# A feature-interaction tower on eight cores: gathers paced by products, products ahead of sums in every slot

## The chip, the cores and the metric

The kernel runs on all 8 cores of one Trainium2 chip. Each core works alone on an eighth of the batch (256 of 2048 rows) and there is no traffic between cores. The metric is the device time of the slowest core in microseconds (us).

## The reference, cut to what matters

Rows of 39 embedding tables are gathered, two "compressed interaction" layers form products of features, and a small dense network ends it:

```
e   = stack([tbl_f[ids[:, f]] for f in range(39)])      # (B, 39, 16)
z0  = e[b,h,d] * e[b,m,d]                                # 39 x 39 pairs
y0  = relu(W0 @ z0 + b0)                                 # 128 maps per row and d
h   = y0[:, :64];  direct0 = y0[:, 64:]
z1  = h[b,h,d] * e[b,m,d]                                # 64 x 39 pairs
y1  = relu(W1 @ z1 + b1)                                 # 128 maps
z   = sum over d of [direct0, y1]
out = relu(relu([z, dense_ctx] @ W_top1 + b1) @ W_top2 + b2) @ W_top3
```

## The kernel before, in words

**Tiles.** A core's 256 rows are cut into nine tiles: tile 0 of 16 rows, tiles 1 to 7 of 32, tile 8 of 16. With the 16 dimensions a tile has 512 columns (256 for tiles 0 and 8). Work comes in *jobs*, two chunks of 128 contracted rows each. Layer 0 of a tile is the jobs q0 to q3 (*sums*): TensorE adds pairs of feature rows of `xt` by a selection matrix into the PSUM buffers `bb` (`broadcast`), ScalarE squares them into `z` (`squares`), and TensorE multiplies by the layer's weights and accumulates in one PSUM bank `y0p` (`weigh`). Layer 1 is the jobs p0 to p9 (*products*): VectorE multiplies `xm` (features, spread over partitions by DMA) with `y2` (the hidden maps, spread by one matmul `spread` for jobs p0 to p4 and one for p5 to p9), and TensorE accumulates them in the one PSUM bank `y1p`. ScalarE empties these banks with `layer0_out` (to `yhl` and `r0`) and `layer1_out` (to `r1`).

A *whole* job is weighed as float32, four passes of 0.43 us together; a *split* job is cut into a high part `zh` (ScalarE, line 569 for products, 506 for squares) and a low part `zl` (VectorE or GpSimd, line 359) and takes six short matmuls.

**Slots.** The program is a static software pipeline. Slot t holds the products of tile t, the sums of tile t+1 and, at the mark x0, the feature rows `xt` of tile t+2 (`x_high` on ScalarE, then `x_low` on VectorE or, for late tiles, GpSimd). The list `ORDER` gives the order of jobs in a slot for every engine; each engine walks it on its own and waits on semaphores. TensorE weighs a job 5 jobs later than it broadcasts (`LAG`; 3 in slot 0). VectorE may run ahead by the 9 buffers of `z`. Some steps hang on a place in the list: ScalarE runs `layer1_out(t - 1)` at place 5 of slot t (`Y1_AT`), after whatever it has for the job there, and `layer0_out(t + 1)` at `Y0_AT`.

**Features.** GpSimd gathers a tile's features in 10 indirect DMAs (5 for tiles 0 and 8) to `xg`. SyncE stores them to a DRAM scratch `feature_rows` (`store`), waits, reads them back with features on partitions into `xf` (`fetch`), and spreads them into `xm` (`load`, 2.5 MB for a full tile, not before the last product of tile t-2). Tiles 0 and 1 are instead *turned*: their `xf` comes straight from `xg` by one DMA per gather. The first 25 gathers (three tiles) are issued at once; the ten of tile t+3 then follow the products of slot t, each after a wait on `s_prod`.

Of the kernel before, what the change touches and what calls it, by code (L numbers as in the profile page):

```python
# [59 lines left out]
ORDER = [("q", 0), ("q", 1), ("p", 0), ("p", 1), ("q", 2), ("p", 2), ("q", 3), ("p", 3), ("p", 4),  # L60
         ("x", 0), ("p", 5), ("p", 6), ("p", 7), ("p", 8), ("p", 9)]

AHEAD = [("p", 0), ("p", 1), ("p", 2)]
ORDER_FIRST = AHEAD + [job for job in ORDER if job not in AHEAD]
# [6 lines left out]
GATHER_AHEAD = 3  # L71
GATHERS_AT = (0, 0, 1, 1, 2, 3, 4, 5, 6, 7)
POOL_FROM = 2
POOL_LOW = POOL_LATE = [("p", 3), ("p", 7)]
POOL_LAST = [("p", 1), ("p", 4), ("p", 7)]
X_POOL = 6
# [13 lines left out]
TURNED = 2  # L90
W1_HALVES = (slice(0, NP1 // 2), slice(NP1 // 2, NP1))
TURN_AT = (4,)
# [3 lines left out]
Y0_AT = ORDER.index(LAST_Q) + LAG + 1  # L96
Y1_AT = 5
X_LOW_AT = ORDER.index(("x", 0)) + 3
# [21 lines left out]
def order(t):  # L120
    return ORDER_FIRST if t == 0 else ORDER


def load_parts(u):
    return ((0, 2), (2, NG1)) if u == 0 else ((0, 4), (4, NG1)) if u == 1 else ((0, NG1),)
# [14 lines left out]
ZJ = [(t, job) for t in range(-1, NT) for job in order(t) if job[0] != "x" and tile_of(t, job) is not None]  # L140
# [77 lines left out]
def dlrm_cin_tower(nc, table, idx_d, qa_d, qb_d, w1_d, sel_d, pairs_d, b0_d, b1_d,  # L218
                   t1_d, bt1_d, t2_d, bt2_d, t3_d, dense_d, xtile, out):
    with ExitStack() as ctx:  # L220
# [148 lines left out]
        def _(sp):  # L369
# [63 lines left out]
            load(NT - 1)  # L433
# [6 lines left out]
        def _(pool):  # L440
# [10 lines left out]
            for u in range(GATHER_AHEAD):  # L451
# [3 lines left out]
            done = 0  # L455
            for t in range(NT):
                for n, job in enumerate(order(t)):
                    if job[0] == "p" and t + GATHER_AHEAD < NT and job[1] in GATHERS_AT:

                        pool.wait_ge(s_prod, N_PROD[t, job])  # L460
                        for g in range(NG[t + GATHER_AHEAD]):
                            if GATHERS_AT[g] == job[1]:
                                gather(t + GATHER_AHEAD, g)
                    if n == X_LOW_AT and X_POOL <= t + 2 < NT:

                        pool.wait_ge(s_lo_p, done)
                        x_low(pool, t + 2)
                        pool.wait_ge(s_xt, t + 3)
# [11 lines left out]
        def _(act):  # L480
# [80 lines left out]
            for t in range(NT):  # L561
                for n, job in enumerate(order(t)):
# [28 lines left out]
        def _(dve):  # L591
# [57 lines left out]
            for t in range(NT):  # L649
                for n, job in enumerate(order(t)):  # L650
# [37 lines left out]
        def _(pe):  # L688
# [199 lines left out]
```

## Time and profile before

| what | value |
|---|---|
| median of 3 runs | 251.35 us (249.18 to 253.56) |
| the profiled execution, own time | 249.67 us |
| its span on the slowest core (core 2) | 247.9 us |
| spans of the eight cores | 239.6 to 247.9 us |
| TensorE busy on core 2 | 211.0 us, 85% of the span |
| VectorE / ScalarE / GpSimd busy | 156.4 / 96.5 / 121.0 us |
| DMA | 26.89 MB, 108 GB/s mean |

A busy share is the time in which the profile shows an instruction on the engine; the chain that ended last is followed back from the last instruction through what released each step. 75% of it lies on TensorE, 9% is put down to "another core or an unknown queue".

### The profile page before, as it was taken

To read this page: it belongs to the slowest core of one execution; us is meant where nothing else is said; L and a number is where in the kernel's file an instruction comes from. 1 tells how busy PE (TensorE), PEld (TensorE's weight loads), DVE (VectorE), ACT (ScalarE), POOL (GpSimd) and SP (SyncE) were. 2 spreads that over 40 slices of the span, in tenths; PEclk is the share of its full clock that TensorE was granted. 3 is DMA by queue.
4 is the path that set the end of the run, shared out by engine and by line. 5 is a ranking of instruction groups with operands and counts; after the bars stand their busy time and mean duration, and the time that the engine had idled before them with its cause. 6 is when DMAs were issued, how large, how long until landed. Compare 5 with 4: busy or idle time off the path is not lost.

```text
span 247.9 us, 2161 instructions; the slowest of 8 cores (239.6 to 247.9 us)
## 1 busy us (share of the span) xinstructions
PE 211.0 (85%) x720; PEld 132.6 (54%) x720; DVE 156.4 (63%) x168; ACT 96.5 (39%) x134; POOL 121.0 (49%) x103
## 2 busy tenths in 40 slices
PE   0228116569999999999999999999999999998996
PEld 0217105336744545566466646655665566566985
DVE  2133207034795398789967886886698669957802
ACT  2127021052522425345635635364535344424612
POOL 3778775504385067817883888478004301603300
PEclk9999755759999999999999999999999999999999
DMA  6484746671389958953694589289859995000000
GB/s 126 115 230 102 132 89 115 108 169 18 45 118 189 262 55 117 209 101 51 147 207 67 61 199 189 39 73 195 159 57 109 198 186 96 3 0 0 0 0 4
DMA packets 29546, 26.89 MB, mean 108 GB/s; under 512 B 15292, under 2 KB 19444, under 8 KB 29534
## 3 DMA queue, kind: packets, MB, share of 16 engines
q1 hardware_dynamic: 26542, 24.64, 54.6%
q0 software_dynamic: 2560, 0.66, 3.8%
q10 hardware_dynamic: 432, 1.45, 1.8%
q8 instruction: 6, 0.10, 0.2%
q14 instruction: 6, 0.05, 0.1%
HBM read 25.96 MB, written 0.66 MB: 107 GB/s over the span
## 4 chain that ended last, share of the span: by engine, by line
PE 75%; another core or an unknown queue 9%; ACT 4%; DVE 4%; DMA 3%; issue 2%; POOL 1%; SPq 1%; ACTq 0%
PE y1p L725 32%; PE y0p L725 12%; PE y1p L742 5%; PE y1p L735 5%; PE y1p L736 5%; PE bb L697 5%; DMA qb<-in_qb 3%; DVE z L604 2%; ACT z L503 2%; PE y L706 1%; PE y0p L763 1%; PE bb L777 1%; ACT ph L541 1%; PE y0p L735 1%
## 5 line engine op out<-in xcount | busy, mean ns | idle before, releaser
L443 POOL DMA_INDIRECT xg<-in_table,idx x80 | 83.2, 1040 | 60.7 <-DVE z L604 41.9
L604 DVE TENSOR_TENSOR z<-xm,y 128x1024 f32<-128x1024 f32 (+1 forms) x90 | 95.7, 1098 | 15.3 <-PE y L706 11.1
L725 PE MATMUL y1p<-z,w1s 128*128 128x512 f32 (+1 forms) x232 | 98.5, 557 | 0.7 <-ACT r L524 0.7
L725 PEld LDWEIGHTS y1p<-z,w1s 128*128 128x128 f32 x232 | 44.9, 195 | 35.6 <-issue 30.4
L359 POOL TENSOR_TENSOR zl<-z,zh 128x1024 fp32r<-128x1024 f32 (+1 forms) x15 | 33.0, 2200 | 45.8 <-ACT zh L569 45.5
L503 ACT ACTIVATE z<-bb 128x1024 f32<-128x1024 f32 (+2 forms) x35 | 28.5, 838 | 51.0 <-PE bb L697 37.1
L569 ACT ACTIVATE zh<-z 128x1024 fp32r<-128x1024 f32 (+1 forms) x32 | 30.3, 951 | 35.1 <-DVE z L604 35.1
L697 PE MATMUL bb<-xt,sel 103*128 103x512 f32 (+1 forms) x61 | 29.3, 558 | 13.7 <-DVE xt L365 8.4
L725 PE MATMUL y0p<-z,qw 128*128 128x512 f32 (+1 forms) x84 | 38.1, 589 | 0.0
L359 DVE TENSOR_TENSOR zl<-z,zh 128x1024 fp32r<-128x1024 f32 (+1 forms) x23 | 26.0, 1132 | 6.2 <-ACT zh L569 6.2
L725 PEld LDWEIGHTS y0p<-z,qw 128*128 128x128 f32 x84 | 18.0, 216 | 15.1 <-issue 12.6
L697 PEld LDWEIGHTS bb<-xt,sel 103*128 103x128 f32 x61 | 12.6, 215 | 24.0 <-issue 17.2
L735 PE MATMUL y1p<-zh,ph 128*128 128x512 f32 (+1 forms) x64 | 24.5, 389 | 0.0
L611 DVE TENSOR_TENSOR yhl<-r,yhl 64x512 fp32r<-64x512 f32 (+1 forms) x9 | 9.0, 999 | 24.1 <-ACT r L518 19.0
L736 PE MATMUL y1p<-zh,pl 128*128 128x512 f32 (+1 forms) x64 | 23.1, 366 | 0.0
L706 PE MATMUL y<-yhl,sel 128*128 128x512 f32 (+1 forms) x18 | 10.3, 582 | 9.8 <-issue 9.8
L517 ACT ACTIVATE yhl<-y0p,bias 64x512 fp32r<-64x512 f32 (+1 forms) x9 | 5.7, 636 | 33.0 <-PE y0p L732 16.1
L742 PE MATMUL y1p<-zl,ph 128*128 128x512 f32 (+1 forms) x64 | 18.4, 369 | 0.0
L356 DVE TENSOR_TENSOR zh<-z,zh 32x512 fp32r<-32x512 f32 (+1 forms) x9 | 5.6, 624 | 17.4 <-ACT zh L506 14.2
L735 PEld LDWEIGHTS y1p<-zh,ph 128*128 128x128 f32 x64 | 12.0, 188 | 5.2 <-issue 3.3
L736 PEld LDWEIGHTS y1p<-zh,pl 128*128 128x128 f32 x64 | 12.1, 189 | 2.4 <-issue 0.5
L742 PEld LDWEIGHTS y1p<-zl,ph 128*128 128x128 f32 x64 | 11.5, 188 | 2.1
(63 smaller groups left out, 127.7 us busy)
## 6 DMA issues: line engine op xcount, KB each, us to landing
xm<-feature_rows SPq DMA_DIRECT2D x24, 640.0 KB, 15.7
xm<-feature_rows SPq DMA_DIRECT2D x8, 256.0 KB
xm<-feature_rows SPq DMA_DIRECT2D x4, 384.0 KB
xg<-in_table,idx POOLq DMA_INDIRECT x80
w1s<-in_w ACTq DMA_DIRECT2D x2, 640.0 KB
xm<-feature_rows SPq DMA_DIRECT2D x4, 320.0 KB, 6.7
feature_rows<-xg SPq DMA_DIRECT2D x7, 80.0 KB
t1s<-in_t SPq DMA_DIRECT2D x1, 512.0 KB
```

Source lines behind the costliest of these rows:

```text
L359: engine.tensor_tensor(zl[to], z[at], zh[to].bitcast(F32), ALU.subtract).then_inc(s_lo, 1)
L443: pool.indirect_dma_start(xg[:, k, :], None, table, bass.IndirectOffsetOnAxis(idx[:, k:k + 1], 0))\
L503: last = act.activation(z[at], added, ACT.Square)
L569: act.activation(zh[split_used((t, job))], z[used((t, job))], ACT.Copy).then_inc(s_hi, 1)
L604: dve.tensor_tensor(z[at], xm[:, t % 2, 2 * j:2 * j + 2, c], y2[:, v, c].unsqueeze(1).to_broadcast([P, 2, cols(t)]), ALU.mult).then_inc(s_ ...
L611: dve.tensor_tensor(yhl[direct, c], r0[hidden, c], yhl[hidden, c].bitcast(F32), ALU.subtract)\
L697: mm = pe.matmul(sums(t, job)[:, j, 0:cols(u)], sel[0:KX, c * P:(c + 1) * P], xt[:, u % NX, 0:cols(u)], start=True, stop=True)
L706: pe.matmul(y2[:, v, 0:cols(u)], sel[:, (NQ + v) * P:(NQ + v + 1) * P], yhl[:, 0:cols(u)], start=True, stop=True).then_inc(s_y2, 1)
L725: mm = pe.matmul(y[:, c0], (qw if job[0] == "q" else w1s)[r, c, :], z[r, k, k0, c0], start=(c == 0), stop=(job[0] == "p" and c == NP1 - 1))
L735: pe.matmul(y[:, c0], wh[r, c, :], zh[r, ks, k0, c0], start=(c == 0), stop=False)
L736: pe.matmul(y[:, c0], wl[r, c, :], zh[r, ks, k0, c0], start=False, stop=False)
L742: mm = pe.matmul(y[:, c0], wh[r, c, :], zl[r, ks, k0, c0], start=False, stop=(job[0] == "p" and c == NP1 - 1))
```

## The change

The order of jobs in a slot is another: three products first, then sums between products, and the feature rows of tile t+2 (x0) last instead of at place 9. The first slot has no order of its own any more. Tile 1 is stored and fetched like the later ones and only tile 0 is turned. 15 gathers are issued at once; the other 65 come 10 in slot 0 and 12 in each later slot, after products given by a table. SyncE issues `load(u)` right behind `fetch(u)`, where it issued `load(u - 1)` before, and `x_low` is always on VectorE. Of the sums q2 is now split and of the products p9 is whole.

```diff
-ORDER = [("q", 0), ("q", 1), ("p", 0), ("p", 1), ("q", 2), ("p", 2), ("q", 3), ("p", 3), ("p", 4),
-         ("x", 0), ("p", 5), ("p", 6), ("p", 7), ("p", 8), ("p", 9)]
-
-AHEAD = [("p", 0), ("p", 1), ("p", 2)]
-ORDER_FIRST = AHEAD + [job for job in ORDER if job not in AHEAD]
+ORDER = [("p", 0), ("p", 1), ("p", 2), ("q", 0), ("q", 1), ("p", 3), ("q", 2), ("p", 4), ("q", 3),
+         ("p", 5), ("p", 6), ("p", 7), ("p", 8), ("p", 9), ("x", 0)]
...
-GATHER_AHEAD = 3
-GATHERS_AT = (0, 0, 1, 1, 2, 3, 4, 5, 6, 7)
+FIRST_GATHERED = 2
+GATHERS_PER_SLOT = (10,) + (12,) * (NT - 1)
+GATHERS_AT = {10: (0, 0, 1, 2, 3, 4, 4, 5, 6, 7), 12: (0, 1, 2, 2, 3, 4, 5, 5, 6, 7, 8, 9)}
...
-WHOLE = WHOLE_LATE = [("q", 0), ("q", 2), ("p", 0), ("p", 1), ("p", 2), ("p", 4), ("p", 6), ("p", 8)]
+WHOLE = [("q", 0), ("p", 0), ("p", 1), ("p", 2), ("p", 4), ("p", 6), ("p", 8), ("p", 9)]
...
-TURNED = 2
+TURNED = 1
...
-Y0_AT = ORDER.index(LAST_Q) + LAG + 1
+Y0_AT = ORDER.index(LAST_Q) + LAG
 Y1_AT = 5
-X_LOW_AT = ORDER.index(("x", 0)) + 3
+X_LOW_AT = ORDER.index(("x", 0))
+X_SECOND_AT = 2
...
             turn(0, range(NG[0]))
             store(0)
-            turn(1, range(TURN_AT[0]))
             sp.wait_ge(s_store[0], 16)
             load(0)
-            turn(1, range(TURN_AT[0], NG[1]))
-            store(1)
-            sp.wait_ge(s_store[1], 16)
-            load(1, (0,))
-            for u in range(2, NT):
+            for u in range(1, NT):
                 store(u)
                 sp.wait_ge(s_store[u % 2], 16 * (u // 2 + 1))
                 fetch(u)
-                load(u - 1, (1,) if u == 2 else (0, 1))
+                load(u)
...
-            for u in range(GATHER_AHEAD):
+            for u in range(FIRST_GATHERED):
                 for g in range(NG[u]):
                     gather(u, g)
 
-            done = 0
+            paced = [(u, g) for u in range(FIRST_GATHERED, NT) for g in range(NG[u])]
             for t in range(NT):
-                for n, job in enumerate(order(t)):
-                    if job[0] == "p" and t + GATHER_AHEAD < NT and job[1] in GATHERS_AT:
+                now = paced[:GATHERS_PER_SLOT[t]]
+                paced = paced[GATHERS_PER_SLOT[t]:]
+                for n, job in enumerate(ORDER):
+                    if job[0] == "p" and now:
 
                         pool.wait_ge(s_prod, N_PROD[t, job])
-                        for g in range(NG[t + GATHER_AHEAD]):
-                            if GATHERS_AT[g] == job[1]:
-                                gather(t + GATHER_AHEAD, g)
...
+                        for ug, at in zip(now, GATHERS_AT[GATHERS_PER_SLOT[t]]):
+                            if at == job[1]:
+                                gather(*ug)
...
-                        if t == n == 0:
+                        if t == 0 and n == X_SECOND_AT:
                             x_low(dve, 1)
...
-                    if n == X_LOW_AT and t + 2 < min(NT, X_POOL):
-                        x_low(dve, t + 2)
                     if n == Y_LOW_AT and t + 1 < NT:
                         y_low(t + 1)
+                    if n == X_LOW_AT and t + 2 < NT:
+                        x_low(dve, t + 2)
```

Three places show what moves. The first is ScalarE at the passage from one full slot to the next, before. Line 503 squares a sum to `z`, 506 and 569 write high parts, 490 is `x_high`, 517 and 518 are `layer0_out`, 524 is `layer1_out`; `s_bcast` and `s_main` come from TensorE, `s_prod` from VectorE.

```order
L517 ACTIVATE yhl<-y0p,bias0 64x512 [waits s_ylo,s_red0,s_y2,s_main]
L518 ACTIVATE r0<-y0p,bias0 128x512
L569 ACTIVATE zh<-z 128x1024 [waits s_main,s_prod]
L503 ACTIVATE z<-bb 128x1024 [waits s_main,s_bcast] x2
L506 ACTIVATE zh<-bb 128x1024 [waits s_main]
L503 ACTIVATE z<-bb 128x1024 [waits s_main,s_bcast]
L524 ACTIVATE r1<-y1p,bias1 128x512 [waits s_red1,s_main]
L503 ACTIVATE z<-bb 128x512 [waits s_main,s_bcast]
```

The same stretch of ScalarE now (487, 490, 553, 474, 501, 502 and 508 are the same statements in the same roles).

```order
L501 ACTIVATE yhl<-y0p,bias0 64x512 [waits s_ylo,s_red0,s_y2,s_main]
L502 ACTIVATE r0<-y0p,bias0 128x512
L474 ACTIVATE xt<-xf 39x512 [waits s_bcast,s_xf0]
L487 ACTIVATE z<-bb 128x1024 [waits s_main,s_bcast] x2
L490 ACTIVATE zh<-bb 128x1024 [waits s_main]
L553 ACTIVATE zh<-z 128x1024 [waits s_main,s_prod]
L508 ACTIVATE r1<-y1p,bias1 128x512 [waits s_red1,s_main]
L487 ACTIVATE z<-bb 128x1024 [waits s_main,s_bcast]
L490 ACTIVATE zh<-bb 128x1024 [waits s_main]
```

`layer1_out` now stands behind the squares of q0 and q1, the high part of q1 and the high part of the product p3; the square of q2 now follows it.

The second place is TensorE at the same passage, now. The row of `bb` with two matmuls is the sum q1; the rows of `y1p` behind it are the whole product p9 of the old tile; after the spread to `y2` follows p0 of the new tile.

```order
L681 MATMUL bb<-xt,sel 128x512 [waits s_hi]
L681 MATMUL bb<-xt,sel 128x512
L709 MATMUL y1p<-z,w1s 128x512 [waits s_prod]
L709 MATMUL y1p<-z,w1s 128x512
L690 MATMUL y2<-yhl,sel 128x512 [waits s_prod,s_ylo]
L709 MATMUL y1p<-z,w1s 128x512 [waits s_prod,s_r1]
L709 MATMUL y1p<-z,w1s 128x512
```

Before, the last product of a tile, split, was followed by the spread and by the jobs q0 and q1 on `y0p`; p0, the first job that waits for `s_r1`, came behind these.

The third place is VectorE at the end of slot 0 and the start of slot 1, now. Line 588 makes products, 349 the low part of the rest sum q3, 595 the low part of `yhl`, 600 a reduction, 358 is `x_low`.

```order
L588 TENSOR_TENSOR z<-xm,y2 128x2x256 [waits s_y2,s_main]
L588 TENSOR_TENSOR z<-xm,y2 128x2x256 [waits s_main]
L349 TENSOR_TENSOR zh<-z,zh 32x512 [waits s_hi]
L588 TENSOR_TENSOR z<-xm,y2 128x2x256 [waits s_main] x3
L595 TENSOR_TENSOR yhl<-r0,yhl 64x512 [waits s_r0]
L600 TENSOR_REDUCE htb<-r0 64x32 [waits s_r0]
L358 TENSOR_TENSOR xt<-xf,xt 39x512 [waits s_xhi]
L588 TENSOR_TENSOR z<-xm,y2 128x1024 [waits s_y2,s_main,s_load1_0]
```

`x_low` of tile 2 stood among the products of slot 0 before; it is now the last step of the slot, behind p5, p6, the low part of q3, p7, p8, p9 and the two steps on `r0`.

## Rows read from the trace of the kernel before

**Rows 1.** Cores: span, mean granted TensorE clock.
```profile
core 2: 247.9 us, clock 0.949
core 4: 239.6 us, clock 0.969
core 6: 245.3 us, clock 0.963
```

**Rows 2.** TensorE by stretch, core 2: length, busy, instructions, clock, DMA share, GB/s.
```profile
35.00:60.00 25.00, 16.26 (x38) 0.66 0.57 116
160.00:180.00 20.00, 20.00 (x64) 1.00 0.83 137
```

**Rows 3.** Chain that ended last, core 2: start, length, what.
```profile
59.41 3.46 PE y1p L725 x16
112.95 0.46 PE bb L697 x2
115.03 1.72 PE y0p L725 x4
...
138.09 1.72 PE y0p L725 x4
225.24 0.48 PE y1p L742 x2
```

**Rows 4.** Timeline, core 2: start, length, engine, line, idle before and releaser.
```profile
113.44 1.03 ACT L503 ACTIVATE z<-bb 128x1024 f32<-128x1024 f32 x1 [0.97 <-PE bb L697]
117.99 1.06 ACT L569 ACTIVATE zh<-z 128x1024 fp32r<-128x1024 f32 x1
118.94 0.62 ACT L490 ACTIVATE xt<-xf 39x512 fp32r<-39x512 f32 x1
119.12 3.48 DVE L604 TENSOR_TENSOR z<-xm,y 128x1024 f32<-128x1024 f32 x3
225.74 0.69 ACT L524 ACTIVATE r<-y1p,bias 128x512 f32<-128x512 f32 x1 [2.47 <-PE y1p L742]
226.48 1.13 PE L725 MATMUL y1p<-z,w1s 128*128 128x256 f32 x4 [0.66 <-ACT r L524]
```

**Rows 5.** Timeline, core 2: gather, store and fetch behind product p7, slot 0.
```profile
57.97 0.95 POOL L443 DMA_INDIRECT xg<-in_table,idx  x1 [0.30 <-issue]
60.35 0.38 SPq L392 DMA_DIRECT2D feature_rows<-xg  x1
63.59 0.31 SPq L398 DMA_DIRECT2D xf<-feature_rows  x1
```

**Rows 6.** Timeline, core 4: a fetch, its landing, `x_high`, `x_low`, a short product.
```profile
44.05 0.32 SPq L398 DMA_DIRECT2D xf<-feature_rows  x1
46.40 0.63 ACT L490 ACTIVATE xt<-xf 39x512 fp32r<-39x512 f32 x1 [5.51 <-DMA xf<-feature_rows]
47.07 0.70 DVE L365 TENSOR_TENSOR xt<-xf,xt 39x512 fp32r<-39x512 f32 x1 [3.54 <-ACT xt L490]
47.80 0.69 DVE L604 TENSOR_TENSOR z<-xm,y 128x512 f32<-128x512 f32 x1
```

**Rows 7.** Timeline, core 4, slot 2: a late load and TensorE behind it.
```profile
80.09 2.35 DVE L604 TENSOR_TENSOR z<-xm,y 128x1024 f32<-128x1024 f32 x2 [11.17 <-DMA xm<-feature_rows]
83.63 0.73 PE L742 MATMUL y0p<-zl,qh 128*128 128x512 f32 x2 [3.01 <-DVE zl L359]
84.19 5.29 PE L725 MATMUL y1p<-z,w1s 128*128 128x512 f32 x8
```

**Rows 8.** TensorE by stretch, core 6 (columns as in Rows 2).
```profile
90.00:95.00 5.00, 5.00 (x8) 0.58 0.86 133
```

**Rows 9.** Timeline, start: ScalarE of core 2, then of core 4.
```profile
34.31 0.47 ACT L517 ACTIVATE yhl<-y0p,bias 64x256 fp32r<-64x256 f32 x1 [9.73 <-remote]
35.04 0.62 ACT L490 ACTIVATE xt<-xf 39x512 fp32r<-39x512 f32 x1
...
25.57 0.47 ACT L517 ACTIVATE yhl<-y0p,bias 64x256 fp32r<-64x256 f32 x1 [0.38 <-PE y0p L732]
```

More of the change, by code:

```diff
@@ L89 @@
 NX = 3
-TURNED = 2
+TURNED = 1
 W1_HALVES = (slice(0, NP1 // 2), slice(NP1 // 2, NP1))
-TURN_AT = (4,)
 Y_LOW_AT = 13
@@ L117, in chunks @@
     return [NQ - 1] if job == LAST_Q else [2 * n, 2 * n + 1]
-def order(t):
-    return ORDER_FIRST if t == 0 else ORDER
 def load_parts(u):
-    return ((0, 2), (2, NG1)) if u == 0 else ((0, 4), (4, NG1)) if u == 1 else ((0, NG1),)
+    return ((0, 2), (2, NG1)) if u == 0 else ((0, NG1),)
 def parts(job):
@@ L136, in tile_of @@
     return u if 0 <= u < NT else None
-ZJ = [(t, job) for t in range(-1, NT) for job in order(t) if job[0] != "x" and tile_of(t, job) is not None]
+ZJ = [(t, job) for t in range(-1, NT) for job in ORDER if job[0] != "x" and tile_of(t, job) is not None]
 HEAD = [tj for tj in ZJ if tj[0] < 0]
@@ L151, in count_upto, with by_slot @@
     return out
-def by_slot(t, early, first, late, last):
-    return early if t < POOL_FROM else first if t < NT - GATHER_AHEAD else late if t < NT - 1 else last
+def by_slot(t, early, middle, last):
+    return early if t < POOL_FROM else middle if t < NT - 1 else last
 def whole(t, job):
-    return job in (WHOLE_HEAD if t < 0 else by_slot(t, WHOLE_EARLY, WHOLE, WHOLE_LATE, WHOLE_LAST))
+    return job in (WHOLE_HEAD if t < 0 else by_slot(t, WHOLE_EARLY, WHOLE, WHOLE_LAST))
 def on_pool(t, job):
-    return job in by_slot(t, [], POOL_LOW, POOL_LATE, POOL_LAST) and not whole(t, job)
+    return job in by_slot(t, [], POOL_LOW, POOL_LAST) and not whole(t, job)
 def has_low(t, job):
@@ L395, in fetch, with load @@
             def fetch(u):
-                sp.wait_ge(s_xt, u - 1)
+                if u >= 2:
+                    sp.wait_ge(s_xt, u - 1)
                 sp.dma_start(xf[:, u % 2, 0:cols(u)], rows(u).rearrange("(f s) d -> f (s d)", f=FPAD)[0:F, :])\
                   .then_inc(s_xf[u % 2], 16)
-            def load(u, chosen=(0, 1)):
+            def load(u):
                 if u >= 2:
@@ L405, in load @@
                 for part, (g0, g1) in enumerate(load_parts(u)):
-                    for m in range(XG) if part in chosen else ():
+                    for m in range(XG):
                         one = rows(u).rearrange("(g m s) d -> m g (s d)", g=NG1, m=XG)[m:m + 1, g0:g1, :]
@@ L432, in _ @@
                     sp.dma_start(bt2s[:, :], bt2_d).then_inc(s_top, 16)
-            load(NT - 1)
             for part, columns in enumerate((slice(0, EARLY), slice(EARLY, B))):
@@ L450, in _ @@
             pool.wait_ge(s_index, 1)
-            for u in range(GATHER_AHEAD):
+            for u in range(FIRST_GATHERED):
                 for g in range(NG[u]):
                     gather(u, g)
-            done = 0
+            paced = [(u, g) for u in range(FIRST_GATHERED, NT) for g in range(NG[u])]
             for t in range(NT):
-                for n, job in enumerate(order(t)):
-                    if job[0] == "p" and t + GATHER_AHEAD < NT and job[1] in GATHERS_AT:
+                now = paced[:GATHERS_PER_SLOT[t]]
+                paced = paced[GATHERS_PER_SLOT[t]:]
+                for n, job in enumerate(ORDER):
+                    if job[0] == "p" and now:
                         pool.wait_ge(s_prod, N_PROD[t, job])
-                        for g in range(NG[t + GATHER_AHEAD]):
-                            if GATHERS_AT[g] == job[1]:
-                                gather(t + GATHER_AHEAD, g)
[L464 to L468, printed above, removed]
+                        for ug, at in zip(now, GATHERS_AT[GATHERS_PER_SLOT[t]]):
+                            if at == job[1]:
+                                gather(*ug)
                     if tile_of(t, job) is not None and on_pool(t, job):
                         split_low(pool, t, job, s_lo_p)
-                        done = N_LO_P[t, job]
             for u in range(TURNED):
@@ L561, in _ @@
             for t in range(NT):
-                for n, job in enumerate(order(t)):
+                for n, job in enumerate(ORDER):
                     u = tile_of(t, job)
@@ L649, in _ @@
             for t in range(NT):
-                for n, job in enumerate(order(t)):
+                for n, job in enumerate(ORDER):
                     if job[0] != "x" and tile_of(t, job) is not None:
@@ L791, in _ @@
                 if i < len(ZJ):
-                    t, n = ZJ[i][0], order(ZJ[i][0]).index(ZJ[i][1])
+                    t, n = ZJ[i][0], ORDER.index(ZJ[i][1])
                     for v in range(NV):
```

3 lines of the change are left out of this document (1 added, 2 removed).

## The prediction

> **What bounds the kernel now.** I read the cores first [rows 1]: core 2 of die 0 is the slowest with 247.9 us, core 4 of die 1 needs 239.6. Then TensorE by stretch [rows 2]: on core 2 it is 16.3 us busy of 25 between 35 and 60 us, at a mean granted clock of 0.66 of 2.4 GHz, and from about 60 us on it has no gap. Third the chain of waits [rows 3]: it runs along TensorE, and a full slot lasts from 115.03 to 138.09, 23.06 us, at both ends of which stands the sum q0 being weighed. So whatever makes TensorE wait once a slot adds in full, and what makes another engine faster in the middle adds nothing. Last the timeline [rows 4]: near 226 us there is the one place where a job on `y1p` follows the last job of the older tile directly, because the last slot has no sums. TensorE waits there 0.66 us for line 524.
>
> **The handover of `y1p`.** TensorE's work is what it was: per slot as many split and whole jobs (q2 for p9). Its order is not. p0 of a tile needs the bank that p9 of the older tile fills, with the emptying on ScalarE between. Before, q0 and q1 on `y0p`, 3.1 us, stand between them. Now only the spread does, 0.23 us. The bare price: the last matmuls of p9 end at 225.72 in the chain (225.24 + 0.48 [rows 3]), `layer1_out` starts at 225.74, and p0's four matmuls start at 226.48 and last 1.13 us [rows 4] instead of 0.86 (3.46 for 16, [rows 3]), so they are 1.01 us later than line 524's start. Less the spread this is 0.8 us.
>
> But ScalarE is not free at that moment. In its new order it must first square q0 and q1, write q1's high part and p3's high part. Let b be the end of the sum q1 on TensorE. A square starts 0.03 us after its sum (112.95 + 0.46 against 113.44). It and the high part each take 1.02 and the product's high part 1.06, of which about 0.1 overlaps with the next step (117.99 + 1.06 against 118.94) [rows 3, 4]. Hence `layer1_out` starts at b + 0.03 + 0.92 + 0.92 + 0.95 = b + 2.8, p0 at b + 3.8. TensorE is ready for p0 at b + 1.72 (p9, whole) + 0.23 = b + 1.95. **Wait: 1.85 us.** p3's product is no later than this needs: four products of 1.14 us (3.48 for 3) from the spread of p0 on end 5.1 us after that spread starts, while TensorE needs 4.3 us from there to b; so it is ready at b + 0.8 and ScalarE wants it at b + 1.9.
>
> Slots 2 to 6 pay it: 5 x 1.85 = 9.25. In slot 7 the sums are half as wide, the squares take 0.5 each, and the wait is 1.05. Slot 1 has no high parts and a half-size product before it: ScalarE comes at b + 0.94, its step is 0.47, the wait 0.63. Slot 8 waited before. **Sum 10.9 us.** Its bounds: the 0.8 us everywhere instead gives 5; another 1.06 us for a high part that comes late in each full slot gives 16.
>
> **The features of tile 2.** Before, they are gathered at once and are in `xt` long before slot 1. Now their last gather waits for product p7 of slot 0, and VectorE makes p7 only after the low part of q3, which waits for q3's sum and square. From the end of q3's sum: square and high part 1.1, low part and p7 0.7 each (2.5, say 2.7 with hand-offs), 0.3 + 0.95 for the gather, 1.4 from its end to the store (58.92 to 60.35), 2.4 to 3.2 from store to fetch (3.24 on core 2 [rows 5]; the lower end is what the fetch itself takes), 2.35 to landing, 1.4 for `x_high` and `x_low` [rows 6], 0.1 to TensorE: 11.6 to 12.4. TensorE's work in that time is q2, four short products before the spread and one after it (0.86 each), q3 and the spread: 1.72 + 5 x 0.86 + 0.47 = 6.5. So it waits 5.1 to 5.9 us near the spread and the first sum of slot 1; as a first matmul's load may overlap I take **5.3**. Bounds: 3 if gather and store land faster with the queue empty; 8 if they share it with the load of tile 1, 2.5 MB, now issued right behind tile 1's fetch. Tile 3 has the same shape in slot 1, but with full products: from q3's sum to its own first sum there are 14 us of TensorE work against the same 12, so nothing. Tiles 4 to 8 are gathered earlier and earlier in the slot (after p5, p4, p2, p1, p5 of which the last has most of a slot to spare).
>
> **The clock.** On core 4, 3.0 us of waiting are followed by eight matmuls in 5.29 us where they take 3.46 to 3.6 [rows 3, 7]; on core 6 the clock is 0.58 over the 5 us behind a longer wait, 2.1 us lost [rows 8]. After 5.3 us of waiting I add **1.7**; bounds 0 and 3.4, the loss of core 4 twice. The wait of 0.66 us on core 2 was followed by normal matmuls, so for the handovers I add nothing.
>
> **The rest.** Turning tile 1 costs SyncE ten DMAs; they go and a fetch comes. On core 2 this is worth nothing: ScalarE comes to tile 1's `x_high` at 35.04 without having waited for data, after 9.73 us which the profile puts down to a remote releaser [rows 9]. Bounds -1 and +4 (store, then fetch, 2.4 + 2.35, if they are late). `load(u)` is not later: it waits for the last product of tile u-2 as before and needs some 16 us, against 25 until it is read; the table loads for the top network move behind `load(3)`. This spares core 4 its late load in slot 2, 3.0 + 1.7 us [rows 7], and core 2, which had no such wait, nothing. GpSimd loses three `x_low` and VectorE gains them, beside its 17 us of work in a slot of 25: covered by TensorE; without that cover 0.7 us each. The 65 paced gathers take 1.25 us each on GpSimd, 15 us in a slot, and nobody waits for them except in slots 0 and 1.
>
> **Sum.** The profiled execution took 249.67 us, on core 2. 249.67 + 10.9 + 5.3 + 1.7 = **267.6 us**. The median of the runs is 251.35, 0.7% higher, so the same sum from it is 269.3; I keep 267.6, as most of the rivals lie below.
>
> **Against two rules.** The row at 226 us shows 0.66 us lost by a single handover. The Trainium skill, "TensorE: Matmul & The Clock Gate", section "HAM oscillation — how this bites in real kernels", reports that adding double-buffered PSUM to a small matmul kernel gave no further gain; by it the handovers are free and the sum would be 256.7. The row speaks against it, and the order of ScalarE more so. The clock stayed up after that 0.66 us. "Perfetto Trace Analysis", section "Matmul Optimizations", in the Trainium skill, says that the engine scales its power by utilisation, so matmuls should run back to back; by it each new wait could cost clock as well, and the sum would be rival 3's.
>
> **Rivals.**
> 1. *The waits at the start vanish (not slower).* All cores of die 0 lose time at the start with ScalarE idle for a releaser that the trace does not name, 9.73 us on core 2 at one step, where core 4 has 0.38 [rows 9]. If the ten turning DMAs and the ten extra gathers are what holds it up, the change removes them, and the slowest core is one like core 6: 245.3 [rows 1], less its late load with the clock after it (7.4, worked out as core 4's 4.7 and a second 2.7 of the longer wait and the slower clock [rows 8]), less 1 for an earlier start, plus 17.9, plus 1.8 around the span: 256.6, and 252.6 if tile 2's wait shrinks to 3 and no clock is lost. I take 254.5, 1.3% above 251.35. It decides from the point where die 0 saves 12 us. For it: the stalls lie where those DMAs are. Against: three waits of core 2 lie in different places, some after the turning.
> 2. *A cheaper handover.* ScalarE is reached by TensorE earlier than I think, or the features of tile 2 are ready in time: 249.67 + 5 + 5.3 + 1.7 = 261.7, or 249.67 + 10.9 = 260.6; 261.
> 3. *The clock falls at each passage.* 1.7 us more at seven of them: 279.5.
> 4. *Free handovers*, or another order on the chip than the list says: 249.67 + 5.3 + 1.7 = 256.7.
>
> **How the numbers follow.** Forecast 0.50 (263 to 272 with its bounds), rival 1 0.16, rival 2 0.18, rival 3 0.07, rival 4 0.04; 0.05 remains for cases that I don't see, most of them faster. The range is 254 to 273: below it lies less than half of rival 1 and the unseen cases, above it rival 3 and the last of the forecast's own tail. A measurement tells about 2% from no change, 246.3 to 256.4 us. Faster needs rival 1 and rival 4 together: 0.04. Within 2%: most of rival 1 and part of rival 4, 0.12. Slower: 0.84.
>
> **What would show it.** Right: the period of a full slot 24.9 instead of 23.06; TensorE's first matmul of `y1p` in each slot waiting 1.8 us for the step that writes `r`, with the high part of p3 directly before it on ScalarE; a wait of 5 us for `xt` at the start of slot 1, followed by a low clock. Wrong: TensorE busy without gap from 70 to 210 us (the handover is covered), no idle time before the first sum of slot 1 (tile 2 in time), or a start on die 0 that looks like core 4's (rival 1).

## The result, and the profile after

The changed kernel takes **276.0 us** (median of 4 runs, 271.1 to 280.9) against 250.3 us for the kernel before on the same chip (median of 4 runs). In some runs, whatever the kernel, the cores of one die show a lower clock and end later; all comparisons leave such runs out, two of these four among them, and kernels 5 to 8 below have no ratio because no run of the kernel before was left in their set. The ratio is **1.085, 95% interval 1.077 to 1.094**: slower. The profiled run took 271.3 us, and the others like it 271.1 and 271.2. Against the 249.67 us of the profiled run before, from which the forecast of 267.6 was summed, that is 21.6 us more; 17.9 were forecast.

The cores, first view to read, as for [rows 1]: span and mean granted clock.

```profile
core 0: 267.6 us, clock 0.920
core 1: 258.1 us, clock 0.944
core 2: 259.6 us, clock 0.952
core 3: 269.5 us, clock 0.946
core 4: 267.9 us, clock 0.926
core 5: 257.4 us, clock 0.955
core 6: 255.2 us, clock 0.965
core 7: 264.4 us, clock 0.940
```

Two groups stand there: four cores at 255 to 260 us, four at 264 to 270. They don't follow the dies. They follow the pairs 0/1, 2/3, 4/5 and 6/7: one core of each pair is slow. The same holds in the two other runs of 271 us, once with the same four and once with 0, 2, 4 and 6 (265.0 to 269.4 us, their partners 254.3 to 255.5). The slowest core was core 2 and is core 3.

The page of core 3, the costliest groups (line, engine, output <- inputs, count | busy, mean ns | idle before, and what ended most of it):

```profile
L709 PE MATMUL y1p<-z,w1s 128*128 128x512 f32 (+2 forms) x256 | 112.9, 572 | 9.7 <-ACT r L508 9.6
L681 PE MATMUL bb<-xt,sel 103*128 103x512 f32 (+1 forms) x61 | 31.2, 588 | 31.4 <-DVE xt L358 23.9
L474 ACT ACTIVATE xt<-xf 39x512 fp32r<-39x512 f32 (+1 forms) x9 | 5.2, 577 | 33.9 <-DMA xf<-feature_rows 28.7
```

TensorE is idle 9.6 us before matmuls of `y1p`, for the step that writes `r`, and 23.9 us before sums, for `xt`. Behind the second number stands the third: ScalarE waits 28.7 us for fetched features.

**The handovers.** TensorE on core 2, the first matmuls of `y1p` in slots 2 to 4 (start, length, engine, line, operation [idle before <- releaser]):

```profile
94.31 1.99 PE L709 MATMUL y1p<-z,w1s 128*128 128x512 f32 x4 [1.59 <-ACT r L508]
119.28 1.99 PE L709 MATMUL y1p<-z,w1s 128*128 128x512 f32 x4 [1.59 <-ACT r L508]
144.24 1.99 PE L709 MATMUL y1p<-z,w1s 128*128 128x512 f32 x4 [1.59 <-ACT r L508]
```

The period, from one handover to the next, is 24.96 us where a full slot was 23.06 [rows 3]. ScalarE before the second of them:

```profile
113.58 1.02 ACT L487 ACTIVATE z<-bb 128x1024 f32<-128x1024 f32 x1 [1.84 <-PE bb L681]
115.76 1.02 ACT L487 ACTIVATE z<-bb 128x1024 f32<-128x1024 f32 x1 [1.16 <-PE bb L681]
116.68 1.02 ACT L490 ACTIVATE zh<-bb 128x1024 fp32r<-128x1024 f32 x1
117.58 1.06 ACT L553 ACTIVATE zh<-z 128x1024 fp32r<-128x1024 f32 x1
118.53 0.69 ACT L508 ACTIVATE r<-y1p,bias 128x512 f32<-128x512 f32 x1
```

The second square ends a sum; its high part, p3's high part and the write of `r` follow without a gap, 115.76 + 2.77 = 118.53. That is the chain the forecast wrote out, b + 2.8, with b the end of the sum q1.

**The features.** Idle time of TensorE before the first sum of a slot, core 3:

```profile
38.81 1.19 PE L681 MATMUL bb<-xt,sel 103*128 103x512 f32 x2 [9.55 <-DVE xt L358]
63.90 1.19 PE L681 MATMUL bb<-xt,sel 103*128 103x512 f32 x2 [8.37 <-DVE xt L358]
121.30 1.19 PE L681 MATMUL bb<-xt,sel 103*128 103x512 f32 x2 [5.97 <-DVE xt L358]
```

The rows are tiles 1, 2 and 4. Two matmuls take 1.19 us after each, in place of 0.70 after short waits: the clock is low. Tile 2's wait is on all eight cores (5.55 to 8.37 us). Tile 4's is on four: 3.72 on core 0, 5.97 on core 3, 2.88 on core 4, 3.81 on core 7, just the cores of the slow group. On core 3 the handovers on either side of it are 129.20 - 96.58 = 32.62 us apart, 7.66 more than a period.

The chain of waits of core 3 shows what lies ahead of the waits for tiles 2 and 4 (start, length, what):

```profile
51.24 5.54 DMA xg<-in_table,idx
56.80 2.37 DMA feature_rows<-xg
59.18 3.19 DMA xf<-feature_rows
...
104.88 5.39 DMA xg<-in_table,idx
110.29 2.41 DMA feature_rows<-xg
112.71 7.07 DMA xf<-feature_rows
```

The last gather of tile 2 is handed over at 51.24 + 0.94 = 52.18 and its store goes out at 56.80, 4.6 us later; the forecast took 1.4. And the fetch of tile 4 takes 7.07 us where one took 2.35 [rows 6].

**Where the 21.6 us are.** Take the spread just ahead of the first job that TensorE weighs for slot 2 as a mark. The rows are core 2 before, core 2 after and core 3 after, then core 2 after at the same place of slot 8:

```profile
91.18 0.80 PE L706 MATMUL y<-yhl,sel 128*128 128x512 f32 x1
91.92 0.80 PE L690 MATMUL y<-yhl,sel 128*128 128x512 f32 x1
94.19 0.80 PE L690 MATMUL y<-yhl,sel 128*128 128x512 f32 x1
236.83 0.68 PE L690 MATMUL y<-yhl,sel 128*128 128x256 f32 x1
```

The whole start, with tile 2's wait in it, costs core 2 0.7 us and puts core 3 3.0 us behind core 2 before. The rest: 247.9 + 3.0 + 7.7 (tile 4) = 258.6, and 269.5 is 10.9 more. That remainder can be measured by itself on core 2, which has no wait for tile 4. From the mark of slot 2 to that of slot 8 it takes 134.4 us before (to 225.54) and 144.9 after, 10.6 more, and the end behind it 22.4 and 22.8. These are the handovers.

The small cost of the start is a balance of two large ones. On die 1, which had no stalls at the start to lose, the same mark moves from 76.9 to 80.8 us before to 87.6 to 94.0 after, 7.6 to 17.1 us later from core to core.

### The profile page after: what moved, and what is told of

The parts are those of the page before. It is cut to its first block, busy times and chain, and to the rows that moved or that the text cites. A ratio compares the mean times of both kernels' runs of the same rounds, so it can differ in the third digit from the quotient of the medians.

```text
span 269.5 us, 2130 instructions; the slowest of 8 cores (255.2 to 269.5 us)
## 1 busy us (share of the span) xinstructions
PE 213.7 (79%) x720; PEld 131.6 (49%) x720; DVE 154.3 (57%) x171; ACT 96.0 (36%) x134; POOL 113.8 (42%) x100
## 4 chain that ended last, share of the span: by engine, by line
PE 64%; DMA 15%; ACT 7%; POOL 6%; issue 6%; DVE 2%; SPq 0%; ACTq 0%
PE y1p L709 32%; DMA xg<-in_table,idx 7%; PE y0p L709 6%; POOL xg L431 6%; PE bb L681 6%; DMA xf<-feature_rows 5%; PE y1p L719 3%; PE y1p L726 3%; PE y1p L720 3%; ACT zh L553 2%; ACT r L508 2%; ACT zh L490 2%; DMA feature_rows<-xg 2%; PE y0p L719 2%; PE y0p L726 2%
## 5 line engine op out<-in xcount | busy, mean ns | idle before, releaser
L709 PE MATMUL y1p<-z,w1s 128*128 128x512 f32 (+2 forms) x256 | 112.9, 572 | 9.7 <-ACT r L508 9.6
L709 PEld LDWEIGHTS y1p<-z,w1s 128*128 128x128 f32 (+1 forms) x256 | 50.0, 199 | 51.5 <-issue 32.0
L681 PE MATMUL bb<-xt,sel 103*128 103x512 f32 (+1 forms) x61 | 31.2, 588 | 31.4 <-DVE xt L358 23.9
L553 ACT ACTIVATE zh<-z 128x1024 fp32r<-128x1024 f32 (+1 forms) x26 | 24.0, 928 | 16.0 <-DVE z L588 14.1
L709 PE MATMUL y0p<-z,qw 128*128 128x512 f32 (+1 forms) x60 | 25.3, 557 | 0.0
L719 PE MATMUL y1p<-zh,ph 128*128 128x512 f32 (+2 forms) x52 | 19.0, 372 | 0.0
L720 PE MATMUL y1p<-zh,pl 128*128 128x512 f32 (+2 forms) x52 | 18.4, 361 | 0.0
L474 ACT ACTIVATE xt<-xf 39x512 fp32r<-39x512 f32 (+1 forms) x9 | 5.2, 577 | 33.9 <-DMA xf<-feature_rows 28.7
L709 PEld LDWEIGHTS y0p<-z,qw 128*128 128x128 f32 x60 | 12.1, 205 | 9.4 <-issue 8.2
L490 ACT ACTIVATE zh<-bb 128x1024 fp32r<-128x1024 f32 (+2 forms) x21 | 16.3, 775 | 0.0
L595 DVE TENSOR_TENSOR yhl<-r,yhl 64x512 fp32r<-64x512 f32 (+1 forms) x9 | 5.6, 626 | 16.8 <-ACT r L502 16.7
L726 PE MATMUL y1p<-zl,ph 128*128 128x512 f32 (+2 forms) x52 | 14.6, 362 | 0.0
L719 PEld LDWEIGHTS y1p<-zh,ph 128*128 128x128 f32 (+1 forms) x52 | 9.8, 189 | 4.4 <-issue 3.3
```

Source lines behind the costliest of these rows:

```text
L490: last = act.activation(zh[split_used((t, job))], added, ACT.Square)
L553: act.activation(zh[split_used((t, job))], z[used((t, job))], ACT.Copy).then_inc(s_hi, 1)
L681: mm = pe.matmul(sums(t, job)[:, j, 0:cols(u)], sel[0:KX, c * P:(c + 1) * P], xt[:, u % NX, 0:cols(u)], start=True, stop=True)
L709: mm = pe.matmul(y[:, c0], (qw if job[0] == "q" else w1s)[r, c, :], z[r, k, k0, c0], start=(c == 0), stop=(job[0] == "p" and c == NP1 - 1))
L719: pe.matmul(y[:, c0], wh[r, c, :], zh[r, ks, k0, c0], start=(c == 0), stop=False)
L720: pe.matmul(y[:, c0], wl[r, c, :], zh[r, ks, k0, c0], start=False, stop=False)
```

## The experiments

Each ratio is to the kernel before, timed on the same chip. "Under the change" is the distance from the changed kernel's 271.2 us, which was timed in another set, so a difference of 1 or 2 us is no more than the intervals of the ratios allow. One execution of each kernel was profiled.

**1. The order alone.** The changed order of jobs, with the feature path of before.

```diff
-FIRST_GATHERED = 2
-GATHERS_PER_SLOT = (10,) + (12,) * (NT - 1)
+FIRST_GATHERED = 3
+GATHERS_PER_SLOT = (10,) * 5 + (5,) + (0,) * 3
...
-TURNED = 1
+TURNED = 2
...
+            turn(1, range(TURN_AT[0]))
...
-                load(u)
+                load(u - 1, (1,) if u == 2 else (0, 1))
```

> The changed kernel's order of jobs and split list, with the feature path of the kernel before (three tiles gathered at once, tiles 0 and 1 turned, load(u - 1) behind fetch(u)). If the handover of y1p and the feature path cost separately, this has the handovers alone: a full slot of 24.95 us instead of 23.06, TensorE's waits for layer1_out 9.6 us in seven or eight places, no wait for xt after slot 0, and 250.3 + 10.9 = 261 us. If the order is the whole loss and the feature path only moves waits about: 268 us or more. If the handovers cost only where the feature path is late: under 254 us.

Measured: 261.95 us, ratio 1.041 (1.034 to 1.047), some 10.3 us more than before. After slot 0 no core waits over 0.2 us for `xt`. Core 1 of it:

```profile
62.83 0.70 PE L687 MATMUL bb<-xt,sel 103*128 103x512 f32 x2 [0.16 <-DVE xt L359]
92.87 1.98 PE L715 MATMUL y1p<-z,w1s 128*128 128x512 f32 x4 [1.59 <-ACT r L514]
117.83 1.98 PE L715 MATMUL y1p<-z,w1s 128*128 128x512 f32 x4 [1.59 <-ACT r L514]
```

So the handovers are worth what the forecast gave them, 10.9, within the interval. On die 1 another wait grew: TensorE stands 7.4 to 14.6 us for the same step in slot 2, longest on core 7, the slowest of this run (264.0 us). Behind it VectorE stood for the load of tile 2, the late load of [rows 7]:

```profile
88.55 4.62 DVE L594 TENSOR_TENSOR z<-xm,y 128x1024 f32<-128x1024 f32 x4 [14.85 <-DMA xm<-feature_rows]
```

In the new order the products that need it come ahead of the slot's sums, so TensorE stands longer for it than before (2.7 to 4.3 us on these cores). This profiled run took 265.9 us, the longest of five; in the other four, 261.7 to 262.1 us, core 7 needs 254.9 to 259.3 and the slowest core is always on die 0. The 10.3 us are die 0's.

**2. Three tiles ahead.** The changed kernel, tile 2's ten gathers issued at once.

```diff
-FIRST_GATHERED = 2
+FIRST_GATHERED = 3
```

> The changed kernel with 25 instead of 15 gathers issued at once, so that every paced gather comes one tile earlier. If the waits for xt in slot 1 (6 to 8.4 us) and slot 2 (3 to 6 us on four cores) come from gathers that are issued too late, both go: 271.3 less about 8 and less about 8 on the slowest cores, 254 to 261 us. If the fetch is late because the DMA queue is full of xm, the wait in slot 2 stays and the time is 263 to 266 us.

Measured: 263.8 us, ratio 1.050 (1.041 to 1.059), 7.4 us under the change. Tile 2's wait is gone on die 0 and 2.5 to 3.7 us on die 1; tile 4's is left on one core (1.77). But ScalarE on die 0 again stands at the start for a releaser that the trace does not name, core 1:

```profile
40.46 0.47 ACT L501 ACTIVATE yhl<-y0p,bias 64x256 fp32r<-64x256 f32 x1 [14.54 <-remote]
```

These are the waits of [rows 9]. In the changed kernel die 0 has none. Tile 1 is stored and fetched in both, so it isn't the turning DMAs that bring them: the only difference is when tiles 2 and later are gathered. The time lies above the 254 to 261 expected although the waits for `xt` went: what they gave back, the start took. (263 to 266 had been named for a late fetch, which is not what the trace shows.)

**3. `r` written one job sooner on ScalarE.**

```diff
-Y1_AT = 5
+Y1_AT = 4
```

with VectorE's use of `r` left in its place.

> The changed kernel with layer1_out at place 4 of ScalarE's list, behind the high part of q1 and ahead of the high part of p3. If the queue on ScalarE sizes the handover, it starts 0.95 us sooner in slots 2 to 7, TensorE's wait falls from 1.59 to 0.65 us there, a full slot from 24.96 to 24.0 us, the time by 5 us to 266. If the wait comes from the end of p9 itself, nothing changes: 271.

Measured: 267.3 us, ratio 1.068 (1.055 to 1.081), 4 us under the change. The wait is 0.54 to 0.66 us in each full slot instead of 1.59, that of [rows 4]; core 0:

```profile
198.50 1.98 PE L709 MATMUL y1p<-z,w1s 128*128 128x512 f32 x4 [0.65 <-ACT r L508]
```

5 x 0.94 = 4.7 was to be gained. What stands between p9 and p0 is 0.65 us of bare handover, and the other 0.94 of the 1.59 is ScalarE's queue; the forecast had split its 1.85 into 0.8 and 1.05.

**4. The top network's loads behind tile 6.**

```diff
-TOP_LOAD_AT = 3
+TOP_LOAD_AT = 6
```

> The changed kernel with the 1.03 MB of tables for the top network loaded three tiles later, behind load(6). If these loads hold up the gather, store and fetch of tile 4, the wait for xt in slot 2 (3 to 6 us with a low clock after it, on four of eight cores) goes and the slowest cores fall to the others' level: about 262 us. If it is the load of tile 3 or the late gather, nothing changes: 271 us.

Measured: 270.1 us, ratio 1.072 (1.065 to 1.079), 1.1 us under the change, which is not clear of noise. Three cores still wait for tile 4, 1.87, 2.55 and 3.09 us, in place of four with up to 5.97, and four now wait 1.0 to 3.0 us for tile 3. Core 5:

```profile
119.56 0.70 PE L681 MATMUL bb<-xt,sel 103*128 103x512 f32 x2 [3.09 <-DVE xt L358]
```

The expected 262 is missed: the loads are not by themselves what makes tile 4 late. That they are a part of it would fit the shorter waits, but one profile of each kernel does not show it.

**5, 6 and 7. The kernel before with its early gathers held, with its table loads later, and with both.**

```diff
             for u in range(GATHER_AHEAD):
                 for g in range(NG[u]):
+                    if u == 2:
+                        pool.wait_ge(s_r0, 1)
                     gather(u, g)
```

is the first edit; the second is `TOP_LOAD_AT = 6` again.

> The kernel before, but its ten early gathers of tile 2 start only when tile 0's sums are over (GpSimd waits for s_r0 of slot 0); nothing else. Theory (early gathers hold up die 0's start): ScalarE's waits of 5 to 15 us for an unnamed releaser on die 0 go, as they are absent where tile 2's gathers were paced; the slowest core of die 0 falls from 247.9 towards 243 to 246, and as store and fetch of tile 2 and the second part of load 1 come later, the median is 246 to 249. Rival (those waits come from something else): median 250 to 252, the waits still in the trace.

> The kernel before, with the six loads for the top network issued behind tile 6 instead of tile 3. Theory: on die 1 the late load of slot 2 goes (3.0 us of waiting on core 4 and 1.7 us of low clock behind it), so its cores end some 4 to 5 us sooner; the slowest core is on die 0 and had no such wait, so the median stays at 250 to 252. Rival (die 1's wait has another cause): the wait for L514's xmt in slot 2 is still there.

> Both edits in the kernel before: tile 2's gathers held until the end of tile 0's sums, and the top network's loads behind tile 6. If both mechanisms hold: die 0 without its start waits, die 1 without its late load, median 244 to 248. If only the loads matter: 250 to 252.

Measured: 265.0, 264.7 and 263.6 us, the kernel before 265.0 in the same set. The expected times can't be judged from that. The waits can be looked at in the traces, in which die 0 has a mean granted clock of 0.87 to 0.93. Holding did not take ScalarE's waits away on die 0, it shifted them. In kernel 5 those over 5 us end at 53 to 57 us, where they ended at 34 to 51; core 0, ScalarE (the last row is GpSimd, the first gather after the hold):

```profile
56.86 0.68 ACT L519 ACTIVATE yhl<-y0p,bias 64x512 fp32r<-64x512 f32 x1 [10.34 <-remote]
27.52 1.01 POOL L443 DMA_INDIRECT xg<-in_table,idx  x1 [4.05 <-ACT r L520]
```

Behind the hold there are 20 gathers in one run without a gap, to 52.7 us. So the waits go with the run of gathers, and a hold that only moves the run does not remove them: the expectation that they would go failed.

Moving the table loads (kernel 6) was to take away die 1's waits for the late load of tile 2. On cores 4 to 7 they are 3.08, 0.98, 2.25 and 1.43 us, in the profile of before 3.01, 2.65, 4.28 and 3.39. But the hold alone, with the loads in their old place, has 1.63, 2.35, 1.66 and 4.31, and kernel 7, with the loads moved too, none on core 4 and 2.09, 3.05 and 4.91 on the others. So "goes" is refuted, and a smaller effect can't be told from what changes by itself.

**8. Tile 4 gathered sooner.** The changed kernel with fifteen gathers in slot 1.

```diff
-GATHERS_PER_SLOT = (10,) + (12,) * (NT - 1)
+GATHERS_PER_SLOT = (10, 15) + (12,) * (NT - 2)
```

> The changed kernel, with fifteen gathers in slot 1 instead of twelve, so that tile 4's last gather follows an earlier product of slot 2. Theory (tile 4's gathers end too late): the waits of 2.9 to 6.0 us for xt in slot 2 on cores 0, 3, 4 and 7 go with the low clock behind them, and the slow group (264 to 269.5 us) falls to 256 to 262; median 262 to 265. Rival (the transfers behind the gathers are late whatever the gathers do): a wait of the same size stays, median 269 to 272.

Measured: 266.2 and 269.9 us. Tile 4's wait is on two cores instead of four (0.44 us on core 5 and 2.90 on core 7). Kernels 10 and 12 below show the same, six cores without the fifteen gathers and two with them (12 has `Y1_AT = 4` besides), so it does hang on the last gather's place. The time hardly followed: core 7, the slowest of the profiled run, has 8.87 us for tile 1 and 8.95 for tile 2 besides. The 262 to 265 expected for this kernel is missed.

**9. The pacing alone.** The order of before, with the timetable of the change, tile 1 fetched, and the features' split at the slot's end.

```diff
+FIRST_GATHERED = 2
+GATHERS_PER_SLOT = (10,) + (12,) * (NT - 1)
...
-TURNED = 2
+TURNED = 1
...
-X_LOW_AT = ORDER.index(("x", 0)) + 3
+X_LOW_AT = ORDER.index(("x", 0))
```

and `("x", 0)` moved behind `("p", 9)` in `ORDER`, `x_low` always on VectorE and `load(u)` behind `fetch(u)`, as in the change.

> The order of before (sums first in a slot, so no handover of y1p) with the gathers' timetable of the change, tile 1 stored and fetched, and x_high and x_low at the slot's end as there. Theory (pacing and handovers cost separately): no wait for ACT r except the one near the end; the sums of slot 1 are asked for three products sooner, so the wait for tile 2 is 8 to 12 us instead of 5.6 to 8.4, and tiles 3 and 4 are waited for too, 1 to 6 us each; about 10 us under the changed kernel for the handovers, 2 to 6 over it for these waits: 262 to 266. Rival (pacing is cheap, since ScalarE's waits at the start of die 0 go): 253 to 257.

Measured: 283.5 us, ratio 1.136 (1.117 to 1.155), well over the 262 to 266 expected. Core 0, tiles 2, 3, 4 and 6:

```profile
61.36 2.05 PE L696 MATMUL bb<-xt,sel 103*128 103x512 f32 x4 [9.38 <-DVE xt L366]
92.64 1.19 PE L696 MATMUL bb<-xt,sel 103*128 103x512 f32 x2 [9.38 <-DVE xt L366]
124.81 1.19 PE L696 MATMUL bb<-xt,sel 103*128 103x512 f32 x2 [5.14 <-DVE xt L366]
180.53 1.19 PE L696 MATMUL bb<-xt,sel 103*128 103x512 f32 x2 [2.79 <-DVE xt L366]
```

The wait for tile 2 is near what was expected (6.2 to 10.8 us over the cores); those for tiles 3 and 4 reach 10.1 and 9.4 where I gave them at most 6. And I had not seen the last: 2.8 us and somewhat more for tiles 5 and 6, the same number whatever the gathers do (tile 6: 2.77 to 2.79 on all eight). There ScalarE takes up the split without waiting for data; it stands too late in the slot for sums that come first. Pacing with the old order is then worse than both edits together (ratios 1.136 and 1.085), while the order alone costs 1.041. The position of the features' split ahead of sums that come first, though, costs a part of this 1.136 that the change doesn't pay, so the kernel does not price the pacing by itself.

**10. Tile 2 gathered sooner.** The changed kernel, the ten gathers of slot 0 behind products 0 to 3.

```diff
-GATHERS_AT = {10: (0, 0, 1, 2, 3, 4, 4, 5, 6, 7), 12: (0, 1, 2, 2, 3, 4, 5, 5, 6, 7, 8, 9)}
+GATHERS_AT = {10: (0, 0, 0, 1, 1, 1, 2, 2, 2, 3), 12: (0, 1, 2, 2, 3, 4, 5, 5, 6, 7, 8, 9)}
```

> The changed kernel with the ten gathers of slot 0 paced by products 0 to 3 instead of 0 to 7. Theory (tile 2's wait comes from its last gather's place): the last gather ends some 8 us sooner, the wait of 5.6 to 8.4 us before the first sum of slot 1 falls below 1.5, with its low clock; ScalarE keeps its start free of long waits, as the gathers are still paced; 263 to 266. Rival A (gathers this close bring ScalarE's waits back on die 0): those waits of 5 to 15 us in its trace, 266 to 271. Rival B (store and fetch are late whatever the gathers do): tile 2's wait stays above 4.

Measured: 266.8 us, ratio 1.069 (1.057 to 1.081), 4.4 us under the change. ScalarE has no long wait on die 0. Tile 2's wait is 2.5 to 5.4 us: below 5.6 to 8.4, but far from the 1.5 expected, and the time is just above the 266 expected. So rival B is right in part: store and fetch stay late though the gathers are sooner. Kernel 12 suggests why.

**11. The order of before with these gathers.**

```diff
-GATHERS_AT = {10: (0, 0, 1, 2, 3, 4, 4, 5, 6, 7), 12: (0, 1, 2, 2, 3, 4, 5, 5, 6, 7, 8, 9)}
+GATHERS_AT = {10: (0, 0, 0, 1, 1, 1, 2, 2, 2, 3), 12: (0, 1, 2, 2, 3, 4, 5, 5, 6, 7, 8, 9)}
```

against kernel 9.

> The order of before with the paced gathers, tile 2's on products 0 to 3 of slot 0. If tile 2 comes in time, nothing waits at the handovers and ScalarE starts freely on die 0, this beats both: 244 to 249. If tiles 3 and 4, asked for three products sooner than in the changed kernel, are late by 3 to 8 us each: 252 to 260. Either way under the kernel that has the change's timetable in slot 0.

Measured: 280.8 us, ratio 1.125 (1.112 to 1.137). Not the kernel that beats both: it is 1% under kernel 9, less than the intervals, and the waits of kernel 9 stay, tile 2's at 3.6 to 9.1 us. Of the expectation only the last sentence held, and that barely.

**12. Three repairs of the changed kernel together**: the gathers of kernel 10, the fifteen of kernel 8, and `Y1_AT = 4` of kernel 3.

> The changed kernel with three repairs together: tile 2's gathers on products 0 to 3, fifteen gathers in slot 1, and the writing of r one job sooner on ScalarE. If the three costs add up: handover waits 0.65 instead of 1.59 (about -5), tile 2's wait gone (-6 to -8), tile 4's wait gone on most cores (-0 to -5): 254 to 261. It then still pays the seven shorter handovers, and stays over the kernel before. Rival (one of the waits takes the place of another): 264 or more.

Measured: **257.6 us**, ratio 1.031 (1.014 to 1.047): 13.6 us under the change and still over the kernel before. The time is as expected, but one of its terms is not: tile 2's wait was to go and is 3.5 to 7.1 us. Kernel 3 alone brought 4 us and kernel 10 alone 4.4; the other 5 are left by subtraction, with tile 4's wait now on two cores (1.31 and 2.86 us). All cores lie between 250.3 and 256.2 us; the slow group is gone. Core 2, GpSimd's last gather of tile 2, SyncE (SPq) and TensorE:

```profile
41.98 0.94 POOL L431 DMA_INDIRECT xg<-in_table,idx  x1 [0.30 <-issue]
34.22 4.14 SPq L402 DMA_DIRECT2D xm<-feature_rows  x4
53.11 0.38 SPq L385 DMA_DIRECT2D feature_rows<-xg  x1
61.51 1.19 PE L681 MATMUL bb<-xt,sel 103*128 103x512 f32 x2 [7.08 <-DVE xt L358]
```

The last gather is issued by 42.92 and the store that waits for its data goes at 53.11: 10.2 us later. In the changed kernel on the same core the last gather started at 51.14 and the store went at 55.80. So 9.2 us sooner at the gather are 2.7 at the store. Between them runs the load of tile 1, four DMAs of 640 KB issued from 34.22 on. The same core by stretches (us, busy time of PE, PEld, DVE, ACT, POOL, granted clock, DMA share, GB/s):

```profile
44.00:50.00 6.00, 6.00 (x19) 3.20 (x18) 1.49 (x3) 1.80 (x3) 0.00 (x0) 1.00 0.91 164
50.00:56.00 6.00, 4.09 (x18) 2.92 (x16) 2.44 (x4) 1.25 (x2) 0.00 (x0) 1.00 0.85 156
```

The DMA engines are busy 0.91 and 0.85 of the time without a gather being issued. That the gathers land only when that load drains is argued from these rows; a kernel with the load of tile 1 held back was not tried.

## Why the prediction came out as it did

**Handovers, 10.9 forecast: right.** 1.59 us of waiting instead of 1.85 in a full slot, but the four matmuls behind it take 1.99 instead of 1.88, and the period is 24.96, forecast 24.9. Slot 1 shows 0.24 to 0.38 (0.63 forecast), slot 7 0.93 (1.05). The order alone costs 10.3 us, and slots 2 to 8 of core 2 are 10.6 us longer. The Trainium skill, "TensorE: Matmul & The Clock Gate", section "HAM oscillation — how this bites in real kernels", reports that double-buffering PSUM gave a thin matmul kernel no further gain. Carried over, this makes the handovers free, as rival 4 has them; here 9.6 us of idle time stand before `y1p` on core 3, so it does not carry over.

**Tile 2, 5.3 forecast: the step is right, the term too small.** The wait is 5.55 to 8.37 us, on core 3 even above the upper bound of 8. The part that missed is "1.4 from its end to the store": 4.6 measured on core 3. The forecast had that case as its bound of 8, "if they share it with the load of tile 1". It should have been the value taken, since the rows it rested on, 58.92 to 60.35 [rows 5], are of a moment when the DMA engines were 0.11 busy (core 2 before, 58 to 61 us); in the changed kernel they are 0.89 busy from 50 to 56 us on core 3.

**The clock, 1.7 forecast, and no loss at handovers: right in kind, too small behind tile 2.** The clock falls behind the waits for `xt`, to 0.52 on core 3 from 62 to 70 us. The work from 63.90 to 69.37 there takes 5.5 us where the same matmuls take 2.7 at full clock (0.47 for the two sums, 0.86 for the four short ones, each twice): 2.8 us lost, within the bound of 3.4. Behind tile 4's wait it is 7.66 - 5.97 = 1.7. The clock is 1.00 in the slots with handovers alone, so rival 3 is out. The Trainium skill, "Perfetto Trace Analysis", section "Matmul Optimizations", says that the engine scales its power by utilisation and that matmuls should therefore run back to back. Nothing here speaks against it, but a gap of 1.6 us cost no clock.

**The start, nothing on core 2: wrong.** "On core 2 this is worth nothing", as it comes late "without having waited for data". In fact the waits of [rows 9] on die 0, 14.7 to 23.6 us a core in the profile of before, are all absent. That is rival 1's mechanism, to which I gave 0.16. It paid for tile 2's wait: the mark in slot 2 is 0.7 us later on core 2 and 3.0 on core 3, where the forecast's terms give 5.3 + 1.7 = 7.0. It did not bring rival 1's time, because what die 0 gained it then lost waiting for tiles 1 and 2 (9.55 and 8.37 us on core 3). Die 1, with nothing to gain, shows what these tiles and the clock cost: its marks are 7.6 to 17.1 us later, where the forecast has 7.0. A part of this is tile 1, stored and fetched instead of turned; its wait was 4.8 to 5.8 us on these cores and is 6.8 to 9.3.

**Tiles 3 and 4 to 8, nothing: wrong for tile 4.** "Gathered earlier and earlier in the slot" counted the place of the gathers and left out the queues they share. On four cores tile 4 is 2.9 to 6.0 us late, 7.66 us of a slot on core 3. The last gather's place is a part that showed (kernels 8, 10 and 12). The table loads did not show as one (kernel 4). The fetch took 7.07 us on core 3, with the load of tile 4 issued 0.38 us behind it, but 2.0 to ScalarE's step on core 2, where the load follows as closely (0.37 us); so the load alone does not explain it. The cores that are late are one of each pair, and which one changes from run to run. That points at something that the two cores of a pair share; no experiment here tested it, and what it is stays open. For tile 3 "nothing" held within 0.9 us.

So 267.6 for 271.3 is partly luck: the terms for tile 2 and the clock came to 7.0 where core 3 lost more than that (8.4 and 2.8 us) and the stalls that went brought it to 3.0, tile 4 was missing with 7.7, and -4.0 + 7.7 is the 3.7 us between the two. The direction and half of the amount came from the handovers, which were worked out row by row.

## What to carry to other kernels

When one PSUM bank passes from a job to the next on the same engine, price the pass as the bare step of the emptying engine plus everything queued in front of it; here 0.65 and 0.94 us, each slot. When loads are paced by compute, a transfer's lateness can be set by what the DMA engines are already working through, so read the time from the last small transfer to its consumer in a stretch where a bulk load is in flight, not in a quiet one. When some cores are late and others not, compare several runs by pairs of cores before looking for a cause inside one core. And a stall at the start that a change removes is worth only the difference to the next thing that is late: write that one down beside it.

## What the runs showed of the hardware

- The store that waits for a tile's gathers went out 10.2 us after the last gather was issued beside a bulk load of 2.5 MB, 4.6 us after one issued towards such a load's end, and 1.4 us with the DMA engines nearly idle [rows 5].
- ScalarE's long waits for an unnamed releaser at the start on die 0 stand in every kernel that issues tile 2's ten gathers without pacing (before, kernels 1, 2 and 5 to 7; up to 16.8 us). No kernel that paces them has one over 3.3 us on die 0 between 21 and 60 us (the change, kernels 3, 4 and 8 to 12); the one longer wait is outside that stretch, 4.68 us at 71 us on core 1 of kernel 8. What the releaser is stays open; holding the gathers moved the waits.
- A wait of 1.6 us, once per 25 us, left the granted clock at 1.00 in all slots. Of TensorE's waits from 48 us on in the profiles of the changed kernel and of kernels 1 to 4 and 8 to 12, none of up to 2.46 us was followed by the lower level, all of 3.1 us and more were, and of those from 2.49 to 2.99 us most. The fall comes during the wait or up to some 2 us after work has begun again: on core 5 of kernel 2, behind 3.72 us, the first two matmuls still take 0.70 us, and the clock goes from 1.00 to 0.50 one microsecond later.
- In every run of 271 us of the changed kernel one core of each pair 0/1, 2/3, 4/5 and 6/7 ended 9 to 15 us behind its partner, and the slow one changed between runs.
